# A mask moved to PSUM for the Mamba scan, and every last product on GpSimd

**Trace summary.** One profiled execution on the slowest core, in us unless ns is written; L12 is line 12 of the kernel. 1 busy time (PEld: TensorE's weight loads), 2 busy tenths in 40 slices (PEclk: granted clock), 3 DMA queues, 4 the chain that ended last, 5 costly groups with the idle time before them and its releaser, 6 DMA issues.

```text
span 3025.7 us, 68461 instructions
## 1 busy us (share of the span) xinstructions
PE 2248.7 (74%) x21747; PEld 1340.8 (44%) x21747; DVE 2491.7 (82%) x3457; ACT 1494.5 (49%) x2938; POOL 1666.0 (55%) x2681
## 2 busy tenths in 40 slices
PE   0156565453656468899889988998999889889997
PEld 0011112121111135666566656666665666566665
DVE  9897989998969778788778877888788878778883
ACT  0164644444545234555555555555555555455553
POOL 0064653332838546666566656665666666666653
PEclk9956667777655579999999999999999999999999
DMA  9301023330000017766765566667657766775676
GB/s 353 113 0 41 0 106 125 114 108 0 0 25 0 0 40 168 192 174 164 179 192 164 162 179 190 169 174 184 194 154 185 198 171 156 186 194 164 171 185 182
DMA packets 310280, 412.68 MB, mean 136 GB/s; under 512 B 29508, under 2 KB 244040, under 8 KB 297928
## 3 DMA queue, kind: packets, MB, share of 16 engines
q1 hardware_dynamic: 236488, 378.33, 41.8%
q10 hardware_dynamic: 73728, 33.59, 6.6%
HBM read 267.88 MB, written 76.81 MB: 114 GB/s over the span
## 4 chain that ended last, share of the span: by engine, by line
DVE 25%; PE 25%; DMA 14%; issue 14%; POOL 9%; SPq 7%; ACT 3%; DVEq 1%; POOLq 0%; ACTq 0%
PE strip L873 8%; DMA z<-in_xz 6%; DMA out<-ob 6%; DVE strip L1237 5%; POOL O L510 5%; PE strip L916 5%; PE strip L905 5%; SPq L391 4%; POOL WT L503 3%; DVE WT L1133 3%; DVE T L1261 3%; DVE WT L1127 3%; DVE V L966 3%; PE bank L892 2%; DMA V<-values 2%
## 5 line engine op out<-in xcount | busy, mean ns | idle before, releaser
L1237 DVE SCALAR_TENSOR_TENSOR strip<-z,dw,strip 128x512 f32<-128x512 f32 x640 | 483.0, 755 | 143.2 <-PE strip L873 128.0
L905 PE MATMUL strip<-A,V 120*32 120x64 f32 x16384 | 533.4, 299 | 60.3 <-DMA V<-values 47.6
L905 PEld LDWEIGHTS strip<-A,V 120*32 120x32 f32 x16384 | 471.1, 128 | 107.3 <-ACT O L763 43.5
L1261 DVE TENSOR_TENSOR T<-hat 128x648 f32<-128x648 f32 x512 | 494.1, 1005 | 15.0 <-POOL Wb L555 11.4
L534 POOL TENSOR_TENSOR T<-T 128x144 f32<-128x144 f32 x256 | 145.8, 569 | 568.5 <-DVE T L1261 568.5
L873 PE MATMUL strip<-z,dwd 128*128 128x512 f32 x768 | 373.8, 624 | 33.3 <-ACT z L743 20.3
L503 POOL TENSOR_TENSOR WT<-V,A 128x512 f32<-128x512 f32 x128 | 177.1, 1385 | 367.0 <-DVE V L1079 367.0
L708 ACT ACTIVATE hat<-omb 128x288 f32<-128x288 f32 x256 | 102.9, 402 | 516.6 <-issue 196.9
L916 PE MATMUL strip<-O,op 128*128 128x512 f32 x512 | 269.6, 653 | 54.1 <-DVE ob L1276 54.1
L743 ACT ACTIVATE z<-z,zab 128x128 f32<-128x128 f32 x576 | 235.0, 488 | 143.2 <-DMA z<-in_xz 134.7
L832 PE MATMUL bank<-O,cst 128*128 128x512 f32 x256 | 242.4, 1054 | 62.8 <-POOL O L510 32.1
(11 more groups left out here) (174 smaller groups left out, 4172.6 us busy)
## 6 DMA issues: line engine op xcount, KB each, us to landing
V<-values SPq DMA_DIRECT2D x256, 480.0 KB
A<-in_xb SPq DMA_DIRECT2D x64, 1024.0 KB, 6.7
z<-in_xz SPq DMA_DIRECT2D x32, 1152.0 KB, 8.4
xn<-in_xp SPq DMA_DIRECT2D x32, 1024.0 KB, 9.3
values<-vrow SPq DMA_DIRECT2D x128, 256.0 KB
A<-WT ACTq DMA_DIRECT2D x512, 64.0 KB, 5.9
A<-WT SPq DMA_DIRECT2D x512, 64.0 KB, 5.8
out<-ob SPq DMA_DIRECT2D x128, 256.0 KB, 6.5
```

The source lines that it names most:

```text
L905: mm = nc.tensor.matmul(av_ps[32 * j:32 * j + 32, s % SG, n * 64:(n + 1) * 64], V[0:IN, v0 + 32 * j:v0 + 32 * j + 32], A_p[0:IN, :, :, j, ...
L1237: own.did_as(nc.vector.scalar_tensor_tensor(out=acc, in0=src, scalar=dw[:, k:k + 1], in1=acc, op0=ALU.mult, op1=ALU.add), "depthwise")
L1261: ins = nc.vector.tensor_tensor(dst, y, x, ALU.mult)
```

**Starting point.**

| what | value |
|---|---|
| median of three runs | 3017.99 us (3011.17 to 3026.11) |
| the profiled execution's own time | 3027.47 us |
| its span in the profile | 3025.7 us |
| DVE busy | 2491.7 us (82%) |
| PE busy | 2248.7 us (74%) |
| POOL busy | 1666.0 us (55%) |
| ACT busy | 1494.5 us (49%) |
| scan of the states, L1085 | 262.3 us, 2049 ns each, x128 |
| decay product on GpSimd, L503 | 177.1 us, 1385 ns each, x128 |

**Computes.**

```python
def _selective_scan(u, dt, A, B, C, D):
    dA = jnp.einsum('bld,dn->bldn', dt, A)
    dBu = jnp.einsum('bld,bld,bln->bldn', dt, u, B)
    dA_shift = jnp.concatenate([dA[:, 1:], jnp.zeros_like(dA[:, :1])], axis=1)
    dAc = jnp.exp(jnp.cumsum(dA_shift[:, ::-1], axis=1)[:, ::-1])
    x = jnp.cumsum(dBu * dAc, axis=1) / (dAc + 1e-12)
    y = jnp.einsum('bldn,bln->bld', x, C)
    return y + u * D
...
x = x + L0(gn(x))     # mean over W, 2 Mamba layers, product; mean over H, 2 Mamba layers, product
x = x + L1(gn(x))     # deformable convolution of 8 groups, 3x3 taps
```

**Modification.** The mask of the scan is copied once in each layer from SBUF to the PSUM bank that held the first half of dt, and the scan of every tile reads it there. VectorE's `state` is gone, GpSimd's `state` runs for every tile, and all waits for it are on one semaphore.

```diff
+        keep_ps = strip_ps[0][:, 0, :]
...
         def state_done(eng, l, i):
-            n = DT * NS
-            if i % 3 == 0:
-                eng.wait_ge(m_yd, l * ((n + 2) // 3) + i // 3 + 1)
-            else:
-                eng.wait_ge(m_y, l * (n - (n + 2) // 3) + i - i // 3)
+            eng.wait_ge(m_y, l * (DT * NS) + i + 1)
...
                         if i + RG - 1 < DT * NS:
                             decay(i + RG - 1)
-                        if i % 3:
-                            state(i)
+                        state(i)
...
-                        nc.vector.tensor_tensor_scan(scn[:, i % RG, :], keep_seq, gA[:, i % RG, :], 0.0, op0=ALU.mult, op1=ALU.add).then_inc(m_scan, 1)
+                        nc.vector.tensor_tensor_scan(scn[:, i % RG, :], keep_ps, gA[:, i % RG, :], 0.0, op0=ALU.mult, op1=ALU.add).then_inc(m_scan, 1)
...
-                    def state(i):
-                        if i % 3:
-                            return
-                        dve.wait_ge(m_hC, n0 + i + 1)
-                        dve.wait_ge(m_rec, n0 + i + 1)
-                        if i >= RY:
-                            dve.wait_ge(m_acc, n0 + i - RY + 1)
-                        nc.vector.tensor_tensor(ylev[:, i % RY, :], hC[:, i % RG, :], rec[:, i % RG, :], ALU.mult).then_inc(m_yd, 1)
-
+                    own.wait()
+                    own.did(nc.vector.tensor_copy(keep_ps, keep_seq))
                     for i in range(RG - 1):
                         input_term(i)
-                    for i in range(DT * NS + 1):
-                        for what, k in ((scan, i), (input_term, i + RG - 1), (state, i - 1), (times_c, i)):
+                    own.wait()
+                    for i in range(DT * NS):
+                        for what, k in ((scan, i), (input_term, i + RG - 1), (times_c, i)):
```

More of the change, by code:

```diff
@@ L279, in deform_block @@
         m_hC, m_y, m_acc, m_yo, m_out, m_S = (sem(n) for n in "m_hC m_y m_acc m_yo m_out m_S".split())
-        m_own, m_aown, m_up, m_rest, m_mid, m_parts, m_low, m_yd, m_gate = (sem(n) for n in "m_own m_aown m_up m_rest m_mid m_parts m_low m_yd m_gate".split())
+        m_own, m_aown, m_up, m_rest, m_mid, m_parts, m_low, m_gate = (sem(n) for n in "m_own m_aown m_up m_rest m_mid m_parts m_low m_gate".split())
         p2_xn, p2_sq, p2_mm, p2_xm, p2_red, p2_own, p2_norm, p2_prod, p2_sum = (sem(n) for n in "p2_xn p2_sq p2_mm p2_xm p2_red p2_own p2_norm p2_prod p2_sum".split())
@@ L1030, in layers @@
                     n0 = l * (DT * NS)
-                    own = Own(dve, m_own, 0, DT * (KC - 1) + 1 + DT * 3 + DT, l)
+                    own = Own(dve, m_own, 0, DT * (KC - 1) + 1 + DT * 3 + 1 + DT, l)
                     def col(at, e=0):
```

**After the run.** Run time went down by 3.8%.

| what | before | after |
|---|---|---|
| median | 3022.05 us (3011.17 to 3026.19, 4 runs) | 2902.9 us (2899.35 to 2918.72, 4 runs) |
| ratio | | 0.9621 (95% interval 0.9576 to 0.9666) |
| span of the profiled execution | 3025.7 us | 2899.9 us |
| start of the last scan of the fourth layer | 1009.6 us | 896.4 us |
| what follows it | 2016.1 us | 2003.5 us |

Of the 125.8 us between the two spans, 113.2 us lie up to the last scan.

The account below looks back on a forecast made before the run. VectorE and GpSimd, excluding each other, were taken to bound the loop at 3.38 us a tile, then GpSimd at 2.53 us. 0.85 us for 128 tiles, 109 us, less 4 us for copies: 3018 - 105 = 2913 us, range 2890 to 2950 us.

Parts of the forecast that it names:

- What bounds the loop before: Mamba loop: VectorE and GpSimd take turns, and their sum sets the pace, 10.13 us for three tiles, 3.38 us for one.
- The exclusion: Mamba loop: VectorE and GpSimd exclude each other while a VectorE instruction reads two SBUF operands; the change should end this.
- The pace after: Changed loop, per tile: VectorE 2.4 us, GpSimd 2.48 us for two products; GpSimd sets the pace, taken as 2.53 us.
- some waits: Changed loop: allowance that takes the tile from GpSimd's 2.48 us to 2.53 us.
- ScalarE and TensorE need less than that: Changed loop: both engines have less to do for a tile than the 2.53 us taken as its pace.
- The copies: Mask's copy with its two waits, once in each of four layers: about 1 us each, 4 us in all.
- The sum: Whole kernel: 0.85 us for each of 128 tiles, 109 us, less 4 us; 3018 - 105 = 2913 us.
- The way to the other side: Mamba loop: a scan excludes GpSimd wherever its mask lies, giving 3042 us; slower by over 0.5% had chance 0.09.
- second assumption: Last products, exclusion lasting: GpSimd's added third (0.36 us a tile) exceeds VectorE's removed third (0.20 us), costing 20 us.
- the gain from the pace: Mamba loop: 3.38 - 2.53 = 0.85 us for each of 128 tiles, 109 us.
- the charge against it: Four layers: 4 us in all for copying the mask, about 1 us each with two waits.

**Why the prediction was right.**

The main cause, shown: while VectorE's scan read both its mask and its data from SBUF, it and GpSimd's products ran only one after another, and with the mask in PSUM they run together. The kernel fell from 3022.05 to 2902.9 us, ratio 0.9621 (0.9576 to 0.9666). The two halves of the change, each alone:

| mask | every third last product | median | ratio to before |
|---|---|---|---|
| SBUF | VectorE | 3020.11 us | 1 |
| SBUF | GpSimd | 3017.62 us | 0.9988 (0.9966 to 1.001) |
| PSUM | VectorE | 2918.11 us | 0.9663 (0.9641 to 0.9685) |
| PSUM | GpSimd | 2902.9 us | 0.9621 (0.9576 to 0.9666) |

(The first row is the median of 13 runs of the kernel before, and the two ratios below it are to that; the last row's ratio is to the four runs of before that were taken with it, median 3022.05 us. The intervals of the last two rows overlap.)

**What bounds the loop before.** The prediction read from one tile of the kernel before that the scan ends 1.08 us after GpSimd's decay product and GpSimd's last product 1.06 us after the scan, so that all three add up to 3.38 us a tile. That holds: with every last product on GpSimd in both kernels and only the mask moved from SBUF to PSUM, the scan's median fell from 2271 to 1223 ns and that of GpSimd's last product from 2187 to 1276 ns. The exclusion is not the scan's own: when only the product with C was made to read two SBUF operands, in the changed kernel, that product grew from 0.68 to 1.27 us and GpSimd's decay product from 1.27 to 1.72 us, and a tile from 2.46 to 2.90 us. Nor is a scan with two SBUF operands long by itself: one of 516 columns takes 1.23 us while GpSimd is idle.

The Trainium skill names the same condition in GPSIMD Engine Reference, Specifications: GpSimd's SBUF interfaces are shared with VectorE, and instructions of VectorE with two SBUF inputs contend for them. The Trainium skill, in SBUF — State Buffer, "SBUF: two separate sides", calls the shared pair of ports "an exclusive lock, not a bandwidth split". The traces agree: of the scan's 2.27 us before, 1.19 us pass until GpSimd's decay product has ended, and that product takes 1.26 us as if alone; the scan then needs 1.08 us more, close to its 1.22 us in the changed kernel. Two instructions that shared the time would both have grown.

**The pace after.** The prediction took 1.23 us for the scan, 2.4 us a tile for VectorE, 2.48 us for GpSimd, and 2.53 us with some waits. The measured pace is 2.46 us, GpSimd's products back to back at 1.23 us each, with no waits, so the pace was put 0.07 us too high. That GpSimd sets it is shown by halving its last product: the pace fell to 2.31 us and the kernel to 2877.72 us (one run). These 2.31 us are VectorE's own need, 0.1 us less than the prediction's 2.4: the scan lasts 1.22 us, but the next instruction starts 1.14 us after it (215.37 and 216.51 us in the first layer). That size did not matter, as GpSimd was the slower of the two.

The prediction also let ScalarE and TensorE need less than that for a tile. For TensorE this was close: before, it was busy for 63.18 of 90 us at 3.38 us a tile, which is 2.37 us a tile at the lower of its two clock levels (an estimate from these figures), just under 2.46. The granted clock of TensorE rose from 0.50 to 0.82 with the change, and its need fell to 41.74 of 60 us, or 1.71 us a tile.

**The copies.** About 4 us were charged for copying the mask in four layers. A copy takes 0.67 us, and the first layer's first scan starts 0.75 us later (165.44 in place of 164.69 us). All stretches outside the four loops, up to the last scan, grew by 4.9 us together; what the copies have of this was not split off.

**The sum.** The prediction had 0.85 us for each of 128 tiles, 109 us, less 4 us, so 105 us. From its first to its last scan a layer took 104.0 us before and 74.5 us after (164.69 to 268.73 us and 165.44 to 239.95 us in the first; the other three agree within 0.03 us). That is 118.1 us in four layers, 0.92 us a tile, and less 4.9 us it gives the 113.2 us by which the last scan starts earlier. So the gain from the pace was forecast 9 us too small (0.07 us for each of 128 tiles), and the charge against it 1 us too small. The two medians lie 119 us apart; the 6 us beyond these 113 are not explained, and code that was not changed differed by more between single traces (12.6 us). The predicted 2913 us stands 10 us above the median of 2902.9 us, inside the range of 2890 to 2950 us.

**The way to the other side.** It was that a scan excludes GpSimd wherever its mask lies, with 3042 us. The scans of 1223 ns beside a GpSimd that is busy all the time rule it out. Its second assumption, that a further third of the products on GpSimd makes the loop slower while the exclusion lasts (0.36 us added against 0.20 us saved for a tile, 20 us), failed too: with the mask in SBUF and every last product on GpSimd the kernel took 3017.62 us, the same as before. The reason is visible in the kernel before, around a tile whose last product VectorE makes:

```profile
228.43 1.27 POOL L503 TENSOR_TENSOR WT<-V,A 128x512 f32<-128x512 f32 x1
...
231.28 0.68 DVE L1101 TENSOR_TENSOR O<-A 128x512 f32<-128x512 f32 x1
231.44 1.65 POOL L503 TENSOR_TENSOR WT<-V,A 128x512 f32<-128x512 f32 x1 [1.74 <-DVE V L1079]
...
235.20 1.26 POOL L503 TENSOR_TENSOR WT<-V,A 128x512 f32<-128x512 f32 x1
```

GpSimd had one product less there, but stood idle for 1.74 us until VectorE's product with B (L1079), which comes behind the scan, and its decay product (L503) then waited for VectorE's last product (L1101) as well. The two intervals between decay products around it are 3.01 and 3.76 us (starts at 228.43, 231.44 and 235.20 us), 3.38 us on average, against 3.36 us for the tile with two GpSimd products. So the third that VectorE made saved nothing.

What stays open: with the mask in PSUM and the last products shared as before I had expected 2.6 us a tile or more, and it was 2.51; with the product with C on two SBUF operands I had expected 3.04, and it was 2.90. Both times I had put the price of a conflict too high. Nothing was run that splits an instruction into the part that excludes the other engine and the part that does not.

**What to carry to other kernels.**

Where VectorE and GpSimd work side by side, look for instructions that last much longer there than they do alone and end about one undisturbed duration after the other engine's instruction has ended; busy shares near 100% then hide waiting. If a VectorE instruction there has two SBUF operands and one is small and constant, try it in a free PSUM bank. Only after that is it worth asking how to share work between the two: here the sharing alone was worth nothing. Once the exclusion was gone, the last scan started 9.2 us earlier with every last product on GpSimd (896.4 against 905.6 us, one trace each). The medians differ by 15 us (2918.11 and 2902.9 us), but the intervals of their ratios overlap.

**What the runs showed of the hardware that I had not expected.**

TensorE's granted clock in the first layer was 0.50 of full speed before (180 to 270 us, TensorE busy for 63.18 us of 90) and 0.82 after (180 to 240 us, busy for 41.74 of 60): from the lower of the two levels, 1.2 GHz, to mostly the upper, 2.4 GHz. The work of TensorE for a tile was the same, but came every 2.46 us instead of every 3.38 us. With the mask back in SBUF and every last product on GpSimd (3.37 us a tile) it was 0.50 again, 0.80 at 2.51 us a tile, and 0.68 at 2.90 us. These are averages of one stretch in each trace; what made the clock rise was not tested. The additions to y, 1061 ns in the median before, took 697 ns after (both from 180 to 240 us). TensorE did not set the pace in either kernel: after the change it stood idle for 17.7 us of these 60 before the additions to y, waiting for GpSimd's last product, and before the change its need was 2.37 us of 3.38. So the gain did not come from the clock. Had it stayed at the lower level, TensorE would have had only about 0.1 us to spare in a tile of 2.46 us (an estimate, 2.46 - 2.37).

Two instructions that exclude each other do not add their whole durations. The scan that takes 1.22 us undisturbed ends 1.08 us after GpSimd's product, GpSimd's 1.27 us product ends 1.06 us after the scan, and VectorE's 0.68 us product on two SBUF operands ended 0.54 us after a GpSimd product. Some 0.14 to 0.21 us of each are thus done or saved while it waits; which part of an instruction that is, the traces do not show.
